# Other byte offsets for the down weights and the hidden tiles of a gated feed-forward kernel

## The chip, the cores and the metric

The kernel runs on one core of one Trainium2 chip. The metric is the device time of one execution in microseconds, the median of several runs; one more execution is recorded by the profiler, and every row below is from that one.

## The reference

Four sequences of 256 tokens with 256 features pass two gated residual blocks. The first mixes tokens through a sparse, symmetrised similarity matrix; the second, where most of the work lies, is a mixture of eight experts and one shared expert:

```python
x = x + tanh(g_xattn) * xattn(ctx, layernorm(x), Wq, Wk, gamma)   # top 30% of a similarity matrix
y = layernorm(x)
combine = top-2 softmax weights of y @ gate_w.T, spread over 8 experts
g = einsum('bsh,ehi->besi', y, w_gate); u = einsum('bsh,ehi->besi', y, w_up)   # 8 experts, 176 wide
moe = einsum('besh,bse->bsh', einsum('besi,eih->besh', silu(g) * u, w_down), combine)
shared = (silu(y @ sw_gate) * (y @ sw_up)) @ sw_down                  # 704 wide
x = x + tanh(g_ffn) * (moe + shared * sigmoid(y @ shared_gate_w))
```

## The kernel before

The 704 shared and 8 x 176 expert columns are laid side by side and cut into 16 whole chunks of 128 hidden columns and a tail of 64. The kernel handles the four sequences one after another (groups g = 0 to 3). In each, nine slots (m = 0 to 8) handle two chunks each, but slot 2 has chunk 4 and the tail, and slot 8 has one chunk; with the slots of all groups counted through, slot s is slot m = s mod 9 of group s div 9.

The order of each engine's work is written out by hand. TensorE's is: `gate_up(s)`, then `down(s - 2)`, then the next slot; the transposes of `comb` stand between the two chunks of slot 2, those of `adj` behind slot 6's work, those of `y` behind `gate_up` of slot 8, and the logits between the two chunks of slot 0. Weights and activations are split in a high and a low part (`w_hi`, `w_lo`, `yT_hi`, `yT_lo`, `h_hi`, `h_lo`), and each product is made of three matmuls: high by high, high by low, low by high.

- In `gate_up` the stationary operand is a 128 x 128 block of `w_hi` or `w_lo` and the moving operand a 128 x 256 block of `yT_hi` or `yT_lo`. A whole chunk has 12 such matmuls, 24 make a slot; the tail has 6.
- In `down` it is the other way round: the stationary operand is a 128 x 128 block of `h_hi` or `h_lo`, and the moving one is 128 x 256 of `w_hi` or `w_lo`. A chunk has 6 such matmuls, 12 make a slot; the tail has 4 (its down weights lie in the second half of its gate and up columns).

A group so has 198 matmuls in `gate_up` and 100 in `down`, the whole kernel 792 and 400. Each matmul has its own load of the stationary operand, which runs while the matmul before it streams.

Weights come in 13 pieces of 1024 columns (`PIECES`), nine of gate and up and four of down weights, through the ring `raw`; ScalarE writes the high part into `w_hi` (line 533) and GpSimd the low part into `w_lo` (line 959), all in the first group. In `w_hi` and `w_lo` the pieces lie in the order in which they come.

The SBUF tiles are placed one behind the other as they are declared. With that, the offset of each operand's first column in its partition, modulo 512 bytes, is in the kernel before: 0 for every block of `w_hi` and `w_lo`, 448 for every block of `yT_hi` and `yT_lo`, 32 for every block of `h_hi` and `h_lo`. A block of 128 columns of 4 bytes is 512 bytes long, so all blocks of a tile have the same offset. The document writes an operand pair as (stationary offset, moving offset): `gate_up` has (0, 448) and `down` has (32, 0).

Of the kernel before, what the change touches and what calls it, by code (L numbers as in the profile page):

```python
# [28 lines left out]
ACT = mybir.ActivationFunctionType  # L29
F32 = mybir.dt.float32  # L30
F32R = mybir.dt.float32r
U32 = mybir.dt.uint32

P = 128
# [21 lines left out]
PIECE = 1024  # L56
PIECES = [("gu", (0, 1)), ("gu", (2, 3)), ("wd", (0, 1, 2, 3)), ("gu", (4, CHUNKS)),
          ("gu", (5, 6)), ("gu", (7, 8)), ("wd", (4, 5, 6, 7)), ("gu", (9, 10)), ("gu", (11, 12)),
          ("wd", (8, 9, 10, 11)), ("gu", (13, 14)), ("wd", (12, 13, 14, 15)), ("gu", (15,))]
# [2 lines left out]
CONST = C_GW + KD * CW  # L62
WCOLS = PIECE * (len(PIECES) - 1) + 512
RING = 5
EARLY = 6
QUIET = 4

# [1 line left out]
WARM_LOAD, WARM_COPY, WARM_CTX, WARM_QK, WARM_SIM, WARM_ROUND, WARM_STATS, WARM_Y = 7, 1, 9, 2, 2, 2, 6, 1  # L69


def place(kind, chunk):

    for n, (what, chunks) in enumerate(PIECES):
        if what == kind and chunk in chunks:
            return n, n * PIECE + chunks.index(chunk) * (512 if kind == "gu" else 256)


def gu_at(chunk):
    return place("gu", chunk)  # L80
# [10 lines left out]
def chunks_of(m):  # L91

    if m < SH_CH // 2:
        return 2 * m, 2 * m + 1
    if m < C_SLOT:
        return SH_CH - 1, CHUNKS
    return tuple(c for c in (2 * m - 1, 2 * m) if c < CHUNKS)


def pieces_in(m):  # L100

    two = C_SLOT - 1
    if m < two:
        return [EARLY + m]
    if m == two:
        return [EARLY + m, EARLY + m + 1]
    return [n for n in (EARLY + m + 1,) if n < len(PIECES)]

# [5 lines left out]
def build(nc, x, qk_in, const, wpack, out):  # L114
# [4 lines left out]
    with ExitStack() as ctx:  # L119
        def sb(name, shape, dt=F32):  # L120
            return ctx.enter_context(nc.sbuf_tensor(name, shape, dt))

        def sem(name):
            return ctx.enter_context(nc.semaphore(name))

        def bank(name):
# [27 lines left out]
        gw = sb("gw", [P, KD, 2 * CW], F32R)  # L154
        shared_w = sb("shared_w", [P, NB, 2])
        raw = sb("raw", [P, RING, PIECE])
        w_hi = sb("w_hi", [P, WCOLS], F32R)
        w_lo = sb("w_lo", [P, WCOLS], F32R)
        sim = sb("sim", [P, NB - 1, 2, NTOK])
        work = sb("work", [P, 2, NTOK])  # L160
        top8 = sb("top8", [P, 2, 8])
# [22 lines left out]
        c_sb = sb("c_sb", [P, 2, NTOK])  # L184
        act_in = sb("act_in", [P, 1])
        act_out = sb("act_out", [P, 1])
        silu_sb = sb("silu_sb", [P, 2, 512])
        h32 = sb("h32", [P, 2, 512])
        h_hi = sb("h_hi", [P, 3, 512], F32R)
# [5 lines left out]
        x_in = [sem(f"x_in{b}") for b in range(NB)]  # L195
        raw_in = [sem(f"raw_in{s}") for s in range(RING)]
        out_sent = sem("out_sent")
# [7 lines left out]
        yhi_done, tdz_done, cT_copied, silu_done, hhi_done, whi_done = (sem(n) for n in (  # L205
            "yhi_done", "tdz_done", "cT_copied", "silu_done", "hhi_done", "whi_done"))
# [72 lines left out]
        def _(sp):  # L279
            def spread_c(b):  # L280

                sp.wait_ge(cT_copied, b + 1)
                if b >= 2:
                    sp.wait_ge(hid_done, C_SLOTS * (b - 1))
                sp.dma_start(c_sb[:, b % 2, :], cT[:, None, :].to_broadcast([E, P // E, NTOK])).then_inc(c_in, 16)
# [4 lines left out]
            for n in range(len(PIECES)):  # L290
                if n == len(PIECES) - 1:
                    spread_c(0)
                if n >= RING:
                    sp.wait_ge(wlo_done, n - RING + 1)
                w = min(PIECE, WCOLS - n * PIECE)
                sp.dma_start(raw[:, n % RING, 0:w], wpack[:, n * PIECE:n * PIECE + w]).then_inc(raw_in[n % RING], 16)
                if n == 0:
# [231 lines left out]
        def _(act):  # L529
            def weights_hi(n):  # L530
                w = min(PIECE, WCOLS - n * PIECE)
                act.wait_ge(raw_in[n % RING], 16 * (n // RING + 1))
                act.activation(w_hi[:, n * PIECE:n * PIECE + w], raw[:, n % RING, 0:w], ACT.Copy).then_inc(whi_done, 1)  # L533

            def copy_q(b):
                act.wait_ge(qk_ready, b + 1)
# [2 lines left out]
            def copy_k(b):  # L539
                act.activation(kT[:, b * NTOK:(b + 1) * NTOK], qk_bank(b)[DC:2 * DC, 0:NTOK], ACT.Copy).then_inc(k_copied, 1)  # L540
# [95 lines left out]
            for b in range(1, NB):  # L636
                copy_q(b)
                copy_k(b)
            for n in range(1, EARLY):
                weights_hi(n)  # L640
# [285 lines left out]
        @block.gpsimd  # L926
        def _(pool):
            def ln1_coefficients(b):

                v = ln1[:, b, :, :]  # L930
                n = 4 * b
                pool.wait_ge(mv1_done, 2 * (b + 1))
                pool.tensor_scalar(v[:, 0, :], mv1[:, b, :, 1], EPS, None, ALU.add).then_inc(ln1_step, 1)
                pool.wait_ge(ln1_step, n + 1)
                pool.tensor_tensor(v[:, 1, :], v[:, 0, :], half_col, ALU.pow).then_inc(ln1_step, 1)
                pool.wait_ge(ln1_step, n + 2)
                pool.tensor_scalar(v[:, 1, :], v[:, 1, :], c_res, None, ALU.mult).then_inc(ln1_step, 1)
                pool.wait_ge(ln1_step, n + 3)
                pool.tensor_scalar(v[:, 2, :], v[:, 1, :], 1.0, None, ALU.add)
                pool.tensor_tensor(v[:, 3, :], v[:, 1, :], mv1[:, b, :, 0], ALU.mult).then_inc(ln1_step, 1)  # L940
                pool.wait_ge(ln1_step, n + 4)
                pool.tensor_scalar(v[:, 3, :], v[:, 3, :], -1.0, None, ALU.mult).then_inc(ln1_done, 1)

            def first_rstd2():
                for r in range(2):
                    pool.wait_ge(var_ready, r + 1)
                    pool.tensor_tensor(rs2[:, 1, r:r + 1], rs2[:, 0, r:r + 1], minus_half, ALU.pow).then_inc(rs2_done, 1)

            def rstd2(b):
                pool.wait_ge(mv2_done, 2 * (b + 1))  # L950
                pool.tensor_scalar(rs2[:, 0, :], mv2[:, :, 1], EPS, None, ALU.add).then_inc(rs2_step, 1)
                pool.wait_ge(rs2_step, b)
                pool.tensor_tensor(rs2[:, 1, :], rs2[:, 0, :], half_col, ALU.pow).then_inc(rs2_done, 1)

            def weights_lo(n):
                w = min(PIECE, WCOLS - n * PIECE)
                cols = slice(n * PIECE, n * PIECE + w)
                pool.wait_ge(whi_done, n + 1)
                pool.tensor_tensor(w_lo[:, cols], raw[:, n % RING, 0:w], w_hi[:, cols].bitcast(F32),  # L959
                                   ALU.subtract).then_inc(wlo_done, 1)  # L960

            def hidden_lo(s):
                cols = NTOK * sum(c < CHUNKS for c in chunks_of(s % SLOTS))
                pool.wait_ge(hhi_done, s + 1)
                pool.tensor_tensor(h_lo[:, s % 3, 0:cols], h32[:, s % 2, 0:cols], h_hi[:, s % 3, 0:cols].bitcast(F32),  # L965
                                   ALU.subtract).then_inc(hlo_done, 1)

            half_col = minus_half.to_broadcast([P, 2])
            pool.dma_start(const_sb[:, :], const).then_inc(const_in, 16)

            pool.wait_ge(tscal_done, 2)
            pool.tensor_scalar(coef[:, 3:4], tscal[:, 2:3], 0.125, 0.125, ALU.mult, ALU.add).then_inc(coef_step, 1)
            pool.tensor_scalar(coef[:, 0:1], tscal[:, 2:3], -0.5, 0.5, ALU.mult, ALU.add).then_inc(coef_step, 1)
            pool.wait_ge(coef_step, 2)
            pool.tensor_tensor(coef[:, 2:3], coef[:, 3:4], tscal[:, 0:1], ALU.mult).then_inc(coef_step, 1)
            pool.tensor_tensor(coef[:, 1:2], coef[:, 0:1], tscal[:, 0:1], ALU.mult).then_inc(coef_step, 1)
            pool.wait_ge(coef_step, 4)
            ln1_coefficients(0)
            gw_in = gw_raw.rearrange("p (k e) -> p k e", k=KD)
            pool.tensor_copy(gw[:, :, 0:CW], gw_in).then_inc(gw_split, 1)  # L980
            pool.wait_ge(gw_split, 1)
            pool.tensor_tensor(gw[:, :, CW:2 * CW], gw_in, gw[:, :, 0:CW].bitcast(F32), ALU.subtract).then_inc(gw_split, 1)
            for n in range(EARLY):
                if n == QUIET:
                    first_rstd2()
                    pool.wait_ge(y_done, 1 + KD)
                weights_lo(n)
            ln1_coefficients(1)
            for s in range(NSLOT):
                g, m = s // SLOTS, s % SLOTS  # L990
                if m == 7 and g + 1 < NB:
                    rstd2(g + 1)
                hidden_lo(s)
                if g == 0:
                    for n in pieces_in(m):
                        weights_lo(n)
                if m == 1 and g >= 1 and g + 1 < NB:
                    ln1_coefficients(g + 1)
# [60 lines left out]
```

## Time and profile before

| what | value |
|---|---|
| median of 3 runs | 176.37 us (175.97 to 177.31) |
| the profiled execution | 177.39 us, its span 175.5 us |
| granted TensorE clock over the span | 1.000 of full speed |

The span runs from the first to the last instruction of the core. In the rows further down, PE is TensorE's matmuls and PEld its loads of stationary operands, DVE is VectorE, ACT is ScalarE and POOL is GpSimd. Matmuls overlap, and their ends are modelled; the distance from one start to the next is the better measure, and the recorded duration is a second one.

### The profile page before, as it was taken

The page shows a single profiled execution, that of the slowest core. Times are in us where ns is not written, and L with a number is a line of the kernel's source. Part 1 is how long each engine was busy: PE and PEld are TensorE (multiplying, and loading weights), DVE is VectorE, ACT ScalarE, POOL GpSimd, SP SyncE. Part 2 cuts the span into 40 slices and gives each one's busy share as a digit, 9 for nine tenths or more (in the row PEclk, how much of TensorE's full clock was granted, in tenths as well). Part 3 has the DMA queues.
Part 4 walks back from the last instruction along what each step waited for, and adds up shares of the span by engine and source line. Part 5 has one row for each costly group of instructions (what it writes and reads, how often), then busy time and mean ns, then how long its engine had stood idle before and what let it go on. Part 6 is the DMA issues. An engine that isn't in the chain of part 4 may idle for free.

```text
span 175.5 us, 3658 instructions
## 1 busy us (share of the span) xinstructions
PE 171.0 (97%) x1343; PEld 156.9 (89%) x1344; DVE 132.8 (76%) x439; ACT 75.4 (43%) x140; POOL 84.6 (48%) x92
## 2 busy tenths in 40 slices
PE   7999999999999999999999999999999999999993
PEld 2434569999999999999999999999999999999993
DVE  0599979998998797999979797999777712433451
ACT  3358924794445444432261734322424234223330
POOL 2463959799999342522234405522352124133231
PEclk9999999999999999999999999999999999999999
DMA  4995471516000000011000000210000002010001
GB/s 132 288 402 221 124 234 40 204 21 189 2 2 6 2 0 4 11 19 62 2 0 2 4 0 0 34 46 13 4 2 0 4 0 29 7 60 0 0 4 60
DMA packets 4882, 9.79 MB, mean 56 GB/s; under 512 B 480, under 2 KB 3120, under 8 KB 4864
## 3 DMA queue, kind: packets, MB, share of 16 engines
q1 hardware_dynamic: 4816, 9.47, 18.2%
q8 instruction: 11, 0.18, 0.4%
q0 software_dynamic: 48, 0.08, 0.1%
q14 instruction: 7, 0.06, 0.1%
HBM read 7.98 MB, written 1.05 MB: 51 GB/s over the span
## 4 chain that ended last, share of the span: by engine, by line
PE 96%; DVE 1%; issue 0%; DVEq 0%; ACT 0%
PE gate L428 27%; PE up L428 25%; PE down L459 8%; PE down L461 8%; PE down L467 8%; PE gate L492 4%; PE up L492 3%; PE down L323 1%; PE up L314 1%; PE misc L393 1%; PE misc L391 1%; PE misc L376 1%; PE misc L368 1%; PE gate L314 1%; PE sim_ps L461 1%; PE misc L323 1%
## 5 line engine op out<-in xcount | busy, mean ns | idle before, releaser
L965 POOL TENSOR_TENSOR h_lo<-h,h_hi 128x512 fp32r<-128x512 f32 (+1 forms) x36 | 42.1, 1171 | 72.8 <-ACT h_hi L625 69.7
L625 ACT ACTIVATE h_hi<-h 128x512 fp32r<-128x512 f32 (+1 forms) x32 | 19.4, 605 | 40.8 <-DVE h L843 34.5
L428 PE MATMUL gate<-yT_hi,w_hi 128*128 128x256 f32 x136 | 35.9, 287 | 0.2
L428 PE MATMUL gate<-yT_hi,w_lo 128*128 128x256 f32 x136 | 34.6, 278 | 0.0
L959 POOL TENSOR_TENSOR w_lo<-raw,w_hi 128x1024 fp32r<-128x1024 f32 (+1 forms) x13 | 29.9, 2312 | 5.1 <-ACT w_hi L533 4.2
L428 PE MATMUL up<-yT_hi,w_hi 128*128 128x256 f32 x128 | 32.3, 277 | 0.0
L428 PE MATMUL up<-yT_hi,w_lo 128*128 128x256 f32 x128 | 32.3, 276 | 0.0
L459 PE MATMUL down<-w_hi,h_hi 128*128 128x256 f32 x125 | 31.8, 283 | 0.0
L461 PE MATMUL down<-w_lo,h_hi 128*128 128x256 f32 x125 | 31.5, 281 | 0.0
L839 DVE TENSOR_TENSOR h<-gate,c_sb 128x512 f32<-128x512 f32 (+1 forms) x24 | 15.4, 641 | 15.1 <-ACT gate L607 14.6
L428 PE MATMUL gate<-yT_lo,w_hi 128*128 128x256 f32 x136 | 26.7, 277 | 0.0
L703 DVE MAX8 top<-work 128x8 f32<-128x256 f32 x70 | 26.1, 414 | 0.2
L428 PEld LDWEIGHTS gate<-yT_hi,w_hi 128*128 128x128 f32 x136 | 25.6, 188 | 0.6 <-issue 0.5
L707 DVE MATCH_REPLACE8 work<-top,work 128x256 f32<-128x256 f32 x64 | 25.7, 408 | 0.0
L428 PEld LDWEIGHTS gate<-yT_hi,w_lo 128*128 128x128 f32 x136 | 25.6, 188 | 0.0
L428 PE MATMUL up<-yT_lo,w_hi 128*128 128x256 f32 x128 | 25.3, 278 | 0.0
L428 PEld LDWEIGHTS up<-yT_hi,w_lo 128*128 128x128 f32 x128 | 24.1, 188 | 0.0
L428 PEld LDWEIGHTS up<-yT_hi,w_hi 128*128 128x128 f32 x128 | 24.0, 188 | 0.0
L607 ACT ACTIVATE gate<-gate 128x512 f32<-128x512 f32 (+1 forms) x24 | 13.1, 546 | 25.0 <-PE up L428 24.9
L461 PEld LDWEIGHTS down<-w_lo,h_hi 128*128 128x128 f32 x125 | 23.5, 188 | 0.0
L459 PEld LDWEIGHTS down<-w_hi,h_hi 128*128 128x128 f32 x125 | 23.5, 188 | 0.0
L428 PEld LDWEIGHTS gate<-yT_lo,w_hi 128*128 128x128 f32 x136 | 20.6, 188 | 0.0
(156 smaller groups left out, 273.6 us busy)
## 6 DMA issues: line engine op xcount, KB each, us to landing
raw<-wpack SPq DMA_DIRECT2D x12, 512.0 KB, 4.3
xs<-x SPq DMA_DIRECT2D x4, 256.0 KB, 7.8
out<-xs SPq DMA_DIRECT2D x8, 128.0 KB, 1.8
c_sb<-cT SPq DMA_DIRECT2D x4, 128.0 KB
raw<-wpack SPq DMA_DIRECT2D x1, 256.0 KB, 3.5
qk_sb<-qk_in SPq DMA_DIRECT2D x1, 192.0 KB, 6.8
qk_sb<-qk_in SPq DMA_DIRECT2D x1, 96.0 KB, 2.5
const_sb<-const POOLq DMA_DIRECT2D x1, 80.0 KB, 3.4
```

Of the source, the lines that this page charges most:

```text
L428: last = pe.matmul(banks[half][s % 2][:, q * NTOK:(q + 1) * NTOK], w[:, wk], y_part[:, g, k * NTOK:(k + 1) * NTOK], start=(y_part is yT_hi ...
L459: pe.matmul(rows_of_sum(r), h_hi[:, s % 3, rows(q, r)], w_hi[:, at:at + D], start=m in (0, C_SLOT) and q == 0 and new_bank, stop=False, sk ...
L461: return pe.matmul(rows_of_sum(r), h_hi[:, s % 3, rows(q, r)], w_lo[:, at:at + D], start=False, stop=chunks[q] == CHUNKS, skip_group_check ...
L467: return pe.matmul(rows_of_sum(r), h_lo[:, s % 3, rows(q, r)], w_hi[:, at:at + D], start=False, stop=m == SLOTS - 1, skip_group_check=True)
L492: pe.matmul(ps[:, :], idle[:, 0:P], idle[:, :], start=True, stop=True)
L607: act.activation(gate_ps[s % 2][:, 0:cols], gate_ps[s % 2][:, 0:cols], ACT.Silu).then_inc(silu_done, 1)
L625: act.activation(h_hi[:, s % 3, 0:cols], h32[:, s % 2, 0:cols], ACT.Copy).then_inc(hhi_done, 1)
L703: dve.max(top8[:, r, :], source(k, r)).then_inc(topk_step, 1)
L707: dve.match_replace(work[:, r, :], top8[:, r, :], source(k, r), -BIG).then_inc(topk_step, 1)
L839: dve.tensor_tensor(h, gate_ps[s % 2][:, 0:cols].rearrange("p (q n) -> p q n", n=NTOK), c_sb[:, g % 2, None, :].to_broadcast([P, cols // N ...
L959: pool.tensor_tensor(w_lo[:, cols], raw[:, n % RING, 0:w], w_hi[:, cols].bitcast(F32), ALU.subtract).then_inc(wlo_done, 1)
L965: pool.tensor_tensor(h_lo[:, s % 3, 0:cols], h32[:, s % 2, 0:cols], h_hi[:, s % 3, 0:cols].bitcast(F32), ALU.subtract).then_inc(hlo_done, 1)
```

## The change

The down pieces get columns of their own behind the nine gate and up pieces, and start 112 columns (448 bytes) further than these end. 16 columns at the end and a tile `h_pad` of 120 columns that nothing uses set where the tiles behind come to lie. `sb_column` says where a piece lies in SBUF; in HBM the pieces lie as before.

```diff
+DOWN_PAD, END_PAD, H_PAD = 112, 16, 120
+GU = [n for n, (what, _) in enumerate(PIECES) if what == "gu"]
+WD = [n for n, (what, _) in enumerate(PIECES) if what == "wd"]
+DOWN_AT = PIECE * (len(GU) - 1) + 512 + DOWN_PAD
+W_SB = DOWN_AT + PIECE * len(WD) + END_PAD
+
+def sb_column(n):
+    return PIECE * GU.index(n) if n in GU else DOWN_AT + PIECE * WD.index(n)
...
-            return n, n * PIECE + chunks.index(chunk) * (512 if kind == "gu" else 256)
+            return n, sb_column(n) + chunks.index(chunk) * (512 if kind == "gu" else 256)
...
-        w_hi = sb("w_hi", [P, WCOLS], F32R)
-        w_lo = sb("w_lo", [P, WCOLS], F32R)
+        w_hi = sb("w_hi", [P, W_SB], F32R)
+        w_lo = sb("w_lo", [P, W_SB], F32R)
...
+        sb("h_pad", [P, H_PAD])
         silu_sb = sb("silu_sb", [P, 2, 512])
...
-                act.activation(w_hi[:, n * PIECE:n * PIECE + w], raw[:, n % RING, 0:w], ACT.Copy).then_inc(whi_done, 1)
+                act.activation(w_hi[:, sb_column(n):sb_column(n) + w], raw[:, n % RING, 0:w], ACT.Copy).then_inc(whi_done, 1)
...
-                cols = slice(n * PIECE, n * PIECE + w)
+                cols = slice(sb_column(n), sb_column(n) + w)
```

The instructions of every engine, their order, sizes and waits are the same in both kernels; only addresses differ. Modulo 512 bytes the changed kernel has 0 for the gate and up blocks (the tail's down weights, which lie among them, too), 448 for the down blocks of the 16 whole chunks, 448 for `yT_hi` and `yT_lo`, and 0 for `h_hi`, `h_lo`, `h32` and `silu_sb`. So `gate_up` keeps (0, 448), `down` has (0, 448) too, and the 16 `down` matmuls of the tail have (0, 0).

## Rows read from the trace of the kernel before

**Rows 1.** The page: busy time, granted clock, and the chain that ended last.
```profile
PE 171.0 (97%) x1343; PEld 156.9 (89%) x1344; DVE 132.8 (76%) x439; ACT 75.4 (43%) x140; POOL 84.6 (48%) x92
...
PEclk9999999999999999999999999999999999999999
...
PE 96%; DVE 1%; issue 0%; DVEq 0%; ACT 0%
```

**Rows 2.** Who PE waited for, over the whole span.
```profile
PE gate L492 <- DVE act_in L884: 1.2, 1, 1.2
PE gate L492 <- issue: 0.2, 1, 0.2
```

**Rows 3.** Timeline of PE, slots 5 and 6: start, length, instruction, count.
```profile
48.15 0.28 PE L459 MATMUL down<-w_hi,h_hi 128*128 128x256 f32 x1
...
49.09 0.64 PE L467 MATMUL down<-w_hi,h_lo 128*128 128x256 f32 x4
49.56 0.28 PE L428 MATMUL gate<-yT_hi,w_hi 128*128 128x256 f32 x1
...
50.03 0.28 PE L428 MATMUL up<-yT_hi,w_hi 128*128 128x256 f32 x1
...
50.71 0.28 PE L428 MATMUL up<-yT_lo,w_hi 128*128 128x256 f32 x1
...
52.30 0.28 PE L459 MATMUL down<-w_hi,h_hi 128*128 128x256 f32 x1
```

**Rows 4.** Recorded durations by line: ns, least, median and most.
```profile
L428 PE MATMUL up<-yT_hi,w_lo x128: 276/276/281, 27.3 to 168.4; 128*128 128x256 f32 x128
...
L459 PE MATMUL down<-w_hi,h_hi x125: 277/281/364, 35.9 to 171.8; 128*128 128x256 f32 x125
...
L461 PE MATMUL down<-w_lo,h_hi x125: 277/281/285, 36.0 to 171.9; 128*128 128x256 f32 x125
...
L467 PE MATMUL down<-w_hi,h_lo x117: 277/280/285, 36.8 to 172.0; 128*128 128x256 f32 x117
```

**Rows 5.** Timeline of PE, the last three calls of down.
```profile
168.94 0.28 PE L459 MATMUL down<-w_hi,h_hi 128*128 128x256 f32 x1
...
172.38 0.28 PE L467 MATMUL sim_ps<-w_hi,h_lo 128*128 128x256 f32 x1
```

**Rows 6.** Timeline of PE, slot 7, behind the transposes of adj.
```profile
53.72 0.60 PE L368 MATMUL misc<-const_sb,adj 128*128 128x128 f32 x4
...
54.27 0.28 PE L428 MATMUL gate<-yT_hi,w_lo 128*128 128x256 f32 x1
...
56.98 0.28 PE L459 MATMUL down<-w_hi,h_hi 128*128 128x256 f32 x1
```

**Rows 7.** Timeline of PE, slot 11, behind the transposes of comb.
```profile
71.52 0.38 PE L400 MATMUL misc<-const_sb,comb 128*8 128x128 f32 x2
...
71.86 0.28 PE L428 MATMUL gate<-yT_hi,w_lo 128*128 128x256 f32 x1
...
72.45 0.28 PE L459 MATMUL down<-w_hi,h_hi 128*128 128x256 f32 x1
```

**Rows 8.** Timeline of PE, slot 9: the logits and the chunk behind them.
```profile
63.05 0.25 PE L393 MATMUL misc<-gw,yT_lo 128*128 128x10 f32 x1
...
63.72 0.25 PE L393 MATMUL misc<-gw,yT_lo 128*128 128x10 f32 x1
...
64.04 0.28 PE L428 MATMUL gate<-yT_hi,w_lo 128*128 128x256 f32 x1
...
65.29 0.28 PE L459 MATMUL down<-w_hi,h_hi 128*128 128x256 f32 x1
```

**Rows 9.** Timeline, the last weight piece on POOL and slot 8's start on PE.
```profile
55.28 1.32 POOL L959 TENSOR_TENSOR w_lo<-raw,w_hi 128x512 fp32r<-128x512 f32 x1
...
58.41 0.29 PE L428 MATMUL gate<-yT_hi,w_hi 128*128 128x256 f32 x1
```

More of the change, by code:

```diff
@@ L1025 @@
         for c in chunks:
-            at = place(kind, c)[1]
+            n, col = place(kind, c)
+            at = n * PIECE + col - sb_column(n)
             if c == CHUNKS:
```

## The prediction

> **What bounds the kernel now.** I read the page first. TensorE is busy for 97% of the span, at full clock in every slice, and the chain that ended last is 96% TensorE [rows 1]. The list of PE's waits holds 1.4 us in all, at the very start [rows 2]. So the end is set by how many matmuls there are and by the distance from one start to the next; everything else runs beside them. The change leaves the number alone, so only the distance is left to look at.
>
> I took that from the timeline. The reader should count starts, not lengths, since the recorded lengths overlap. In slot 5 the twelve matmuls of `down` go from 48.15 to 49.56 us, and in slot 6 from 52.30 to 53.72 (where the transposes begin) [rows 3, 6]: 1.41 and 1.42 us, some 118 ns each. The 29 distances of the last calls, 168.94 to 172.38, give 118.6 ns [rows 5]. In `gate_up` of slot 6 the six from 50.03 to 50.71 are 113.3 ns apart [rows 3]. The shapes are the same, 128 x 128 stationary and 128 x 256 moving, and both streams run without a gap, yet `down` pays 5 ns more for each matmul. The recorded durations agree: their median is 276 ns in the up product and 280 to 281 in the three lines of `down` [rows 4].
>
> What differs between the two? Not the clock, not the sizes, not a wait. `down` writes other PSUM banks, takes its stationary side from tiles that ScalarE and GpSimd have just written, and has the operand pair (32, 0) where `gate_up` has (0, 448). The change gives `down` exactly `gate_up`'s pair and alters nothing else.
>
> There is one place where (0, 448) is not fast. Behind the transposes of `adj` the gate and up matmuls of slot 7 need 54.27 to 56.98 us for 23 distances, 117.8 ns each [rows 6], and behind the transposes of `comb` the five distances from 71.86 to 72.45 are 118 ns [rows 7]. The same instructions on the same offsets thus know two paces, about 113.3 and 118 ns, and which they take depends on what ran before; the slow one lasted for a whole slot. Behind the logits the pace is fast: 64.04 to 65.29 for eleven distances, 113.6 ns [rows 8].
>
> **The change part by part.** *The offsets of down.* Of 400 `down` matmuls 384 go from (32, 0) to (0, 448). If they take `gate_up`'s common pace, each saves 118.2 - 113.3 = 4.9 ns, and 384 x 4.9 = 1.88 us, all on the path, since PE never waits. The bounds: the closest spacing of any stationary load of this size is that of the logits, 63.05 to 63.72 for six, 111.7 ns [rows 8], which would make it 384 x 6.5 = 2.5 us. At the other end the longest normal duration among `down` rows is 285 ns, 4 more than the median [rows 4], a loss of 1.5 us. I take 1.88, because the pair is the very one of the gate and up rows.
>
> *The tail.* 16 `down` matmuls go from (32, 0) to (0, 0), a pair that no row shows. At 5 ns either way that is 0.08 us; I take nothing and keep it for the range.
>
> *The entry into gate_up.* Behind `down` the first gate matmuls are not yet fast: 49.56 to 50.03 is 0.47 us for four distances, where four at 113.3 make 0.45 [rows 3], so some 0.017 us is lost per entry. Some 30 of the 36 slots are entered straight from `down`. With one pair throughout I expect nothing to settle any more, and take 30 x 0.017 = 0.5 us; between 0 and 0.8.
>
> *The slots behind transposes.* They have (0, 448) before and after, and stay at 118 ns. I take nothing.
>
> *The writers and readers of the moved tiles.* ScalarE, GpSimd and VectorE now write and read at other offsets. Even some per cent on them is hidden: PE's list of waits holds nothing of theirs [rows 2]. What could come late is a weight piece, since a faster PE asks for it sooner. The last low part is there at 55.28 + 1.32 = 56.60 us, and the slot that needs it starts at 58.41 [rows 9]: 1.8 us to spare, while by then six calls of `down` have saved at most 6 x 12 x 6.5 ns = 0.47 us. No new wait.
>
> The sum is 1.88 + 0.5 = 2.4 us, from 177.39 us of the profiled execution, 1.35%. On the median of 176.37 us this gives 174.0 us. What lies outside the span, 1.9 us, is not touched.
>
> A rule speaks against all of this. The Trainium skill, page "TensorE: Matmul & The Clock Gate", section "Part 2: What happens when you issue a matmul", says that TensorE has two independent SBUF read ports, one for the moving operand and one for the load of weights, so that loading the next tile's weights takes no read bandwidth from the running matmul. By that rule the offsets of the pair could not matter, and the sum would be 0 instead of 2.4 us. The trace doesn't refute it by itself, for it shows two paces at one pair, but the 5 ns between two streams of the same shapes must come from something.
>
> **The rivals.** *First, the slow pace is carried on.* Today each `down` has another pair than the gate and up matmuls around it, and a stretch of 118 ns ends with it. With one pair throughout, a stretch that starts slow behind the transposes might stay slow until something of another kind comes: the tail's four at (0, 0), or the logits, behind which the pace is fast [rows 8]. Then in each of three groups 48 gate and up matmuls of slots 3 and 4 and 24 of slots 8 and 0 change from 113.3 to 118, 72 x 4.6 = 0.33 us, in the last group 48, 0.22 us; together 1.2 us lost. Of `down`, 42 matmuls in each of the three groups and 66 in the last gain 4.9 ns, 0.94 us, and some 16 entries 0.3 us. The result is no change, 176.4 us. For it: slot 7 holds its 118 ns for 23 distances with no sign of returning. Against it: nothing in the rows shows that it lasts over a semaphore wait and a change of tiles.
>
> *Second, slower.* The same mechanism without the resets: the fast pace may be reached only because `down`, with its other pair, shifts the beat of loads against matmuls before each `gate_up`. Uniform offsets would take that shift away, and from the first transposes of `comb` on all would run at 118 ns. `down` then gains nothing, and some 640 gate and up matmuls (792 less 72 in the three slots 7, 20 in the tails and 60 ahead of those transposes) go from 113.3 to 118 ns and lose 4.6 each, 2.9 us: 179.3 us. It decides if neither logits nor tail bring the fast pace back. Against it: behind the logits, with no `down` between, it is there [rows 8].
>
> *Third, the offsets are not the cause.* `down` would be slow by its PSUM banks or its freshly written tiles, and the time stays 176.4 us. The rule of the Trainium skill given above ends in this case. Against it: gate and up products change bank every few matmuls too and keep 113.3 ns; and the pace of 118 ns is reached by gate and up matmuls whose tiles were written long before [rows 6].
>
> **How the numbers follow.** The forecast, `down` at the pace of `gate_up`, gets 0.55; its own range is 173.3 (2.5 + 0.5 + 0.08 us saved) to 174.8 (`down` alone, partly at the slow pace behind transposes). The carried slow pace gets 0.20 and offsets without effect 0.15, both at 176.4; the slower case 0.10 at 179.3. About 1%, 1.8 us, is what a measurement of this kernel can tell from no change, so faster is 0.55, no change 0.35, slower 0.10. The range from 173.3 to 176.7 leaves out the slower case, and some of the runs of the unchanged ones.
>
> **What would show it.** In the changed profile the median recorded duration of lines 459, 461 and 467 should fall from 281 to 276 ns, twelve `down` matmuls should take 1.36 instead of 1.42 us, and the first gate matmuls behind a `down` should be 113.3 ns apart at once. Slot 7 should keep 118 ns. If `gate_up` of slots 3, 4 and 8 shows 281 ns, the first rival holds; if `down` stays at 281 while `gate_up` keeps 276, the third. The prediction is wrong if the pair isn't what sets the pace, or if the pace that a stream starts with outlives the change of tiles.

## The result and the profile after

Over 18 runs each, the changed kernel has a median of 175.47 us against 176.44 us; the ratio, without the runs that lie more than 1.5% above the fastest of their kernel, is 0.9936, with a 95% interval of 0.9913 to 0.9958. It is 0.6% faster, some 1.1 us, less than half of the 2.4 us that were forecast, and inside what was called no change. That the median lies within the stated 173.3 to 176.7 us is no merit of the sum: it lies above the forecast's own range, which ended at 174.8, and below the 176.4 of the rivals.

The recorded execution of the changed kernel, 177.37 us, is one of the longer ones; its first gate matmul starts 1.25 us later than before's, ahead of all matmuls whose offsets changed. Such shifts are no matter of this change: in all fifteen traces of this document the time is the start of the first gate matmul, which lies anywhere from 25.2 to 28.1 us, plus the time from there to the last `down` matmul, plus 4.9 to 5.0 us. So traces are compared from the first gate matmul on. The timeline of TensorE shows, for the kernel before, the first gate matmul of each of the four groups (the end of `down` is in [rows 5]):

```profile
26.86 0.36 PE L428 MATMUL gate<-yT_hi,w_hi 128*128 128x256 f32 x1
...
61.66 0.28 PE L428 MATMUL gate<-yT_hi,w_hi 128*128 128x256 f32 x1
...
98.22 0.28 PE L428 MATMUL gate<-yT_hi,w_hi 128*128 128x256 f32 x1
...
134.79 0.28 PE L428 MATMUL gate<-yT_hi,w_hi 128*128 128x256 f32 x1
```

and for the changed kernel (its lines are 13 further down: `gate_up` 441, `down` 472, 474 and 480), with group 1 from the tail's gate matmuls in slot 11 to the start of slot 15:

```profile
28.11 0.36 PE L441 MATMUL gate<-yT_hi,w_hi 128*128 128x256 f32 x1
...
55.41 0.28 PE L441 MATMUL gate<-yT_hi,w_lo 128*128 128x256 f32 x1
...
58.02 0.28 PE L472 MATMUL down<-w_hi,h_hi 128*128 128x256 f32 x1
...
62.74 0.28 PE L441 MATMUL gate<-yT_hi,w_hi 128*128 128x256 f32 x1
...
72.82 0.28 PE L441 MATMUL gate<-yT_hi,w_lo 128*128 128x256 f32 x1
...
73.41 0.28 PE L472 MATMUL down<-w_hi,h_hi 128*128 128x256 f32 x1
...
74.82 0.28 PE L441 MATMUL gate<-yT_hi,w_hi 128*128 128x256 f32 x1
...
77.65 0.28 PE L472 MATMUL down<-w_hi,h_hi 128*128 128x256 f32 x1
...
82.60 0.28 PE L472 MATMUL down<-w_hi,h_hi 128*128 128x256 f32 x1
...
83.07 0.29 PE L441 MATMUL gate<-yT_hi,w_hi 128*128 128x256 f32 x1
...
83.54 0.28 PE L441 MATMUL up<-yT_hi,w_hi 128*128 128x256 f32 x1
...
85.81 0.28 PE L472 MATMUL down<-w_hi,h_hi 128*128 128x256 f32 x1
...
87.17 0.28 PE L441 MATMUL gate<-yT_hi,w_hi 128*128 128x256 f32 x1
...
98.97 0.28 PE L441 MATMUL gate<-yT_hi,w_hi 128*128 128x256 f32 x1
...
135.19 0.28 PE L441 MATMUL gate<-yT_hi,w_hi 128*128 128x256 f32 x1
...
172.43 0.28 PE L480 MATMUL sim_ps<-w_hi,h_lo 128*128 128x256 f32 x1
```

From the first gate to the last `down` matmul the kernel before takes 172.38 - 26.86 = 145.52 us, the changed one 144.32: 1.20 us less. Groups 1 and 2 take 36.23 and 36.22 us instead of 36.56 and 36.57.

The reader should divide these rows by the number of matmuls. At the end of the excerpt `down` takes 85.81 to 87.17 for twelve, 113.3 ns each: that is what the change was to bring [rows 3]. But behind the transposes of `comb` the tail's gate matmuls run at 118 ns (72.82 to 73.41, five), as they did before [rows 7], and now everything behind them does too: `down` 73.41 to 74.82, slot 12 from 74.82 to 77.65 (24 matmuls, 117.9 ns), its `down`, slot 13 and half of the next `down`, 77.65 to 82.60 (42 matmuls, 117.9 ns), where the tail's four stand. Behind these four the stream needs four distances to settle (83.07 to 83.54, 117.5 ns), and from 83.54 to 85.81 it is fast, 113.5 ns. Slot 7, which was slow [rows 6], is fast: 55.41 to 58.02 for 23, 113.5 ns.

The durations by line (least, median, most) show a median of 276 ns for `down`, in the line below and in its two others, where before it was 280 to 281 [rows 4]; that the median fell does not say that all did.

```profile
L474 PE MATMUL down<-w_lo,h_hi x125: 276/276/283, 37.3 to 172.0; 128*128 128x256 f32 x125
```

Group 0 has two waits that the kernel before doesn't have. The list of PE's waits does not hold them, since the recorded lengths overlap; the starts show them. First the kernel before, with the low part of the weight piece for slot 4 and the transposes of `y`; then the changed kernel, with slot 4's start and the row that makes `y` (two halves) beside them:

```profile
39.02 2.42 POOL L959 TENSOR_TENSOR w_lo<-raw,w_hi 128x1024 fp32r<-128x1024 f32 x1
...
59.80 0.60 PE L376 MATMUL misc<-const_sb,y 128*128 128x128 f32 x4
```

```profile
40.29 2.42 POOL L972 TENSOR_TENSOR w_lo<-raw,w_hi 128x1024 fp32r<-128x1024 f32 x1
...
42.60 0.34 PE L441 MATMUL gate<-yT_hi,w_hi 128*128 128x256 f32 x1
42.77 0.28 PE L441 MATMUL gate<-yT_hi,w_lo 128*128 128x256 f32 x1
...
60.27 0.74 DVE L793 TENSOR_SCALAR y<-xs,mv,rs 128x256 f32<-128x256 f32 x2 [0.65 <-POOL rs L966]
...
60.75 0.76 PE L389 MATMUL misc<-const_sb,y 128*128 128x128 f32 x4
```

Before, the low part was there at 41.44 us, 0.04 us ahead of slot 4's start at 41.48. In the changed kernel it came at 42.71, while slot 4 began at 42.60: its second matmul starts 173 instead of 113 ns behind the first, and all of slot 4 and the six `down` matmuls behind it run at 118 ns. The transposes of `y` begin before its second half is there (61.01 us) and stand 160 to 165 ns apart instead of 109, some 0.18 us in all; the stream behind them is fast.

### The profile page after: what moved, and what is told of

Same layout as the page of the kernel before. It is cut to its first block, busy times and chain, and to the rows that moved or that the text cites. A ratio compares the mean times of both kernels' runs of the same rounds, so it can differ in the third digit from the quotient of the medians.

```text
span 175.6 us, 3659 instructions
## 1 busy us (share of the span) xinstructions
PE 171.2 (98%) x1344; PEld 156.0 (89%) x1344; DVE 132.7 (76%) x439; ACT 75.4 (43%) x140; POOL 84.6 (48%) x92
## 4 chain that ended last, share of the span: by engine, by line
PE 96%; DVE 1%; issue 0%; DVEq 0%; ACT 0%
PE gate L441 27%; PE up L441 25%; PE down L472 8%; PE down L474 8%; PE down L480 8%; PE gate L505 4%; PE up L505 3%; PE down L336 1%; PE up L327 1%; PE gate L327 1%; PE misc L406 1%; PE misc L389 1%; PE misc L404 1%; PE misc L381 1%; PE misc L336 1%; PE sim_ps L480 1%
## 5 line engine op out<-in xcount | busy, mean ns | idle before, releaser
L472 PE MATMUL down<-w_hi,h_hi 128*128 128x256 f32 x125 | 31.1, 280 | 0.0
L474 PE MATMUL down<-w_lo,h_hi 128*128 128x256 f32 x125 | 30.9, 278 | 0.0
L441 PE MATMUL up<-yT_lo,w_hi 128*128 128x256 f32 x128 | 25.2, 277 | 0.0
```

Of the source, the lines that this page charges most:

```text
L441: last = pe.matmul(banks[half][s % 2][:, q * NTOK:(q + 1) * NTOK], w[:, wk], y_part[:, g, k * NTOK:(k + 1) * NTOK], start=(y_part is yT_hi ...
L472: pe.matmul(rows_of_sum(r), h_hi[:, s % 3, rows(q, r)], w_hi[:, at:at + D], start=m in (0, C_SLOT) and q == 0 and new_bank, stop=False, sk ...
L474: return pe.matmul(rows_of_sum(r), h_hi[:, s % 3, rows(q, r)], w_lo[:, at:at + D], start=False, stop=chunks[q] == CHUNKS, skip_group_check ...
```

## The experiments

Theory 1: the difference of the two offsets (stationary minus moving, modulo 512 bytes) sets which paces a stream of matmuls can have; at 64, the difference of (0, 448), there are two, and a stream keeps the one that it has until something of another kind comes between. The rivals: an absolute offset counts, or the slow slots are slow for a reason of their own. The first seven runs ask which offsets count, the last six who sets and ends the slow pace. Each of the first seven kernels has a single execution, of which the trace is read; the last six have 6 to 12, and their ratio is to runs of the kernel before on the same chip. "Stretch" is the time from the first gate to the last `down` matmul.

### Which offsets count

**Half of the change each.** In one kernel only the hidden tiles move to 0 (`DOWN_PAD, END_PAD = 0, 0`), in the next only the down weights move to 448 (no `h_pad`).

> Hidden tiles at 0, down weights at 0, so down has (0, 0), gate and up keep (0, 448). Theory 1, the difference of the two offsets sets the pace: (0, 0) is neither 64 as in the gate and up products nor 32 as in the old down; the tail's few matmuls at (0, 0) in the changed kernel needed 114 to 120 ns, so down stays at 117 to 120 ns and the median recorded duration at 281. Rival 2a, the stationary block must start at a multiple of 64 bytes: down at 113.3 ns. Rival 2b, the moving block must start at 448: down at 118.

> Hidden tiles at 32 as before, down weights at 448: down has (32, 448). Theory 1: the difference is 96, a new one, and down is not at the 113.3 ns of the gate and up products unless 96 happens to be as good as 64. Rival 2b, the moving block at 448 is what counts: 113.3 ns. Rival 2a, the stationary start at 32 is what costs: 118 ns as before.

Neither half gains anything: stretches of 145.65 and 145.59 us, against 145.52 before. The durations of `down` rise, first (0, 0), then (32, 448):

```profile
L480 PE MATMUL down<-w_hi,h_lo x117: 281/283/283, 38.1 to 173.4; 128*128 128x256 f32 x117
```

```profile
L471 PE MATMUL down<-w_hi,h_hi x125: 277/283/365, 34.9 to 170.9; 128*128 128x256 f32 x125
```

Both settle at 120 ns a matmul. So neither a stationary start at 0 nor a moving start at 448 is enough: both rivals 2a and 2b fall.

**The same difference at other offsets.** Hidden tiles at 64 and down weights at 0 (`DOWN_PAD, END_PAD, H_PAD = 0, 0, 8`); and a pad of 64 bytes that moves all operands of `gate_up` and `down`.

```diff
+        sb("w_pad", [P, 16])
         w_hi = sb("w_hi", [P, W_SB], F32R)
```

> Hidden tiles at 64, down weights at 0 in the columns behind the others: down has (64, 0), the tail's down too. Theory 1: the difference is 64 as in the gate and up products, so down runs at 113.3 ns in the same stretches as in the changed kernel and at 118 in the slow ones; and since now the tail's down has the same difference too, the slow stretch that begins behind the transposes of comb in slot 2 doesn't end in the middle of slot 2's down but goes on to the transposes of adj, some 70 matmuls longer at 4.6 ns, 0.3 us per group more than in the changed kernel. Rival 2b: down at 118 throughout. Rival 2a: down at 113.3, and no longer slow stretch.

> A pad of 64 bytes ahead of w_hi moves all operands of gate_up and down by 64: (64, 0) for all but the tail's down, which has (64, 64). Differences are those of the changed kernel, 64 and 0. If only the difference of the offsets counts, every slot has the pace that it has in the changed kernel, 113.3 or 118 ns in the same places, and from the first gate matmul to the last down matmul it takes 144.3 us. If the absolute offsets count, (64, 0) needs 118 ns everywhere as in the run with the hidden tiles at 64, and the stretch takes 147 us or more.

The first is a miss for theory 1 as it stood: `down` at (64, 0) runs at 118 ns in every slot, never at 113.3 (median 281 in all three lines; stretch 145.36 us). The second tells why that isn't the whole answer: with (64, 0) everywhere both paces are there, as with (0, 448). Timeline of the second kernel, the `down` behind slots 5 and 14:

```profile
49.36 0.28 PE L473 MATMUL down<-w_hi,h_hi 128*128 128x256 f32 x1
...
50.77 0.28 PE L442 MATMUL gate<-yT_hi,w_hi 128*128 128x256 f32 x1
...
86.11 0.28 PE L473 MATMUL down<-w_hi,h_hi 128*128 128x256 f32 x1
...
87.47 0.28 PE L442 MATMUL gate<-yT_hi,w_hi 128*128 128x256 f32 x1
```

`down` takes 1.41 us in one place and 1.36 in the other, 117.5 and 113.3 ns. So the paces go with the difference, and which of the two a stream takes goes with what it comes from: in the kernel with (64, 0) for `down` alone each entry from `gate_up`, whose pair is another one, ended in the slow pace. The stretch is 145.19 us, between the two expectations: the slow pace stands in other places than in the changed kernel, behind the logits of groups 0, 1 and 3 too.

**Other differences.** All moving tiles at 256 (`DOWN_PAD, END_PAD, H_PAD = 64, 64, 40` and 80 columns ahead of `yT_hi`); only the down weights at 480 (`120, 8, 120`); only these at 384 (`96, 32, 120`).

> yT at 256 and the down weights at 256, stationary blocks at 0: (0, 256) for all but the tail's down at (0, 0). A new difference. If the two streams disturb each other when they come to the same place modulo 512 bytes, half of that apart should be as far as they get: one pace of 111.7 to 113.3 ns and no slow one, some 143 us from the first gate to the last down matmul. If 448 is special, 117 to 120 ns and 147 us or more.

> The changed kernel with the down weights at 480 instead of 448: down has (0, 480), the difference 32 of the kernel before, whose pair is (32, 0); gate and up keep (0, 448). If only the difference sets the pace, down runs at the 118.3 ns of the kernel before with its mixed distances of 115 to 123, gate and up settle to 113.3 behind each down, and from the first gate to the last down matmul it takes 145.5 us. If the stationary start at 32 was what cost, down runs at 113 to 115 ns and the stretch takes 144 us or less.

> The changed kernel with the down weights at 384: down has (0, 384), difference 128, not tried so far. Differences 0, 96 and 256 gave 120 ns, 32 a mixed 118, 64 the pair of paces 113.3 and 118. If 64 is the only good one, down runs at 120 ns and the stretch takes 146 us; if distances beyond 32 bytes are good in steps of 64, 113.3.

At (0, 256) the `gate_up` and `down` matmuls all settle at 120 ns, and the stretch takes 149.99 us:

```profile
L442 PE MATMUL up<-yT_hi,w_lo x128: 277/283/283, 26.3 to 171.8; 128*128 128x256 f32 x128
```

My idea that half of 512 keeps two streams furthest apart is wrong. At (0, 480) `down` has the mixed distances of the kernel before, whose pair (32, 0) has the same difference: a mean distance of 118.1 against 118.3 ns, and 280 ns again:

```profile
L474 PE MATMUL down<-w_lo,h_hi x125: 277/280/285, 35.0 to 172.3; 128*128 128x256 f32 x125
...
L441 PE MATMUL up<-yT_hi,w_lo x128: 276/281/281, 26.3 to 168.7; 128*128 128x256 f32 x128
```

But the second line is a miss: the gate and up matmuls, still at (0, 448), are now mostly slow, and the stretch is 146.92 us instead of 145.5. What a `down` of difference 32 leaves behind is not always the fast pace. At (0, 384) `down` needs 119 ns on average, no good either (146.05 us).

### Who sets the slow pace, and who ends it

**The tail at 480.** The tail's weights get an offset of their own, so that its six gate matmuls right behind the transposes have (480, 448), and its four `down` matmuls (0, 480).

```diff
+TAIL_PAD, TAIL_PIECE = 120, 3
...
-            return n, sb_column(n) + chunks.index(chunk) * (512 if kind == "gu" else 256)
+            return n, sb_column(n) + chunks.index(chunk) * (512 if kind == "gu" else 256) + TAIL_PAD * (chunk == CHUNKS)
```

> The changed kernel, but the tail's gate, up and down weights start at 480 instead of 0: its six gate matmuls behind the transposes of comb have (480, 448), its down matmuls (0, 480), both with the difference 32 of the old down. Nothing else differs. Theory 1: the slow beat that the transposes leave is broken by the six tail matmuls, down and the gate and up products of slots 3 and 4 run at 113.3 ns, which they enter after some five matmuls: 78 matmuls by 4.6 ns in each of three groups and some 30 in the first, 1.2 us less than the changed kernel, 174.0 to 174.4 us. Rival: the pace of 118 ns belongs to those slots or to what the transposes left in the array, and stays through the tail: the time of the changed kernel, 175.1 to 175.5 us.

Ratio 0.9965 (0.9937 to 0.9994), no gain over the changed kernel. In group 1 the timeline shows why:

```profile
76.93 0.28 PE L448 MATMUL gate<-yT_hi,w_hi 128*128 128x256 f32 x1
...
79.65 0.28 PE L479 MATMUL down<-w_hi,h_hi 128*128 128x256 f32 x1
...
80.80 0.28 PE L448 MATMUL gate<-yT_hi,w_hi 128*128 128x256 f32 x1
...
83.63 0.28 PE L479 MATMUL down<-w_hi,h_hi 128*128 128x256 f32 x1
```

In groups 1 to 3 the stream is fast behind the six, where it was slow in the changed kernel: slot 13, 76.93 to 79.65, is at 113.3 ns. But then the tail's own `down`, four matmuls inside the one that begins at 79.65, turned the fast stream slow: slot 14, 80.80 to 83.63, needs 117.9 ns, and so it goes on to the next transposes. In the last group it went on to the end. Four matmuls of another pair can start a slow stretch as well as end one. So can the six: in group 0 the stream was fast ahead of the transposes of `comb`, as in the other groups, and yet from the `down` at 34.94 us to the next transposes all runs at 118 ns.

**All at (0, 448), and the tail's gate at 480 alone.** In one kernel the tail's down weights move to 448 and its gate weights stay at 0, so that `gate_up` and `down` have a single pair throughout; in the other the gate weights are at 480 and the down weights at 448.

```diff
+    return [(0, 512, at), (512, 768, at + 512 + TAIL_GATE_PAD), (768, 1024, at + 768 + TAIL_DOWN_PAD)]
```

> The tail's gate and up weights at 0, its down weights at 448: (0, 448) for every single matmul of gate_up and down. Theory 1: nothing ends the slow pace behind the transposes of comb any more before the next transposes, so in addition to the changed kernel the rest of slot 2's down, slots 5 and 6 and the down of slots 3 and 4 run at 118 ns, some 76 matmuls by 4.6 ns, 0.35 us in each of groups 1 and 2 (36.57 us each), and in the last group all the rest, some 200 matmuls or 0.9 us: 176.3 to 176.8 us, no gain over the kernel before. Rival, uniform offsets are simply best: 174.9 or less.

> The tail's gate and up weights at 480, its down weights at 448, everything else as in the changed kernel (piece 3 is written by three instructions instead of one on ScalarE and GpSimd). So the only pair besides (0, 448) is (480, 448) in the tail's six gate matmuls. Theory 1, a pace is kept as long as the pair is the same, and another pair sets it anew: those six end the slow pace that the transposes of comb leave, as in the run with 480 for the whole tail, and the tail's down no longer brings it back. From group 1 on every slot runs at 113.3 ns; groups 1 and 2 take 35.85 us instead of 36.2, the time is 173.8 to 174.3 us, the 174.0 that was forecast. Rival, the slow pace comes back by itself (waits, other transposes): 175 us or more.

With one pair throughout the gain is gone: ratio 0.9985 (0.9941 to 1.0028), group 2 takes 36.52 us, and group 1, which came in slow from a pause ahead of the transposes of `y`, 37.06. Slot 23 of group 2, the one behind the tail's `down`, is where it differs from the changed kernel; it stays slow, 24 matmuls in 2.82 us:

```profile
117.69 0.28 PE L450 MATMUL gate<-yT_hi,w_hi 128*128 128x256 f32 x1
...
120.51 0.28 PE L481 MATMUL down<-w_hi,h_hi 128*128 128x256 f32 x1
```

The other kernel reaches a ratio of 0.9914 (0.9873 to 0.9954), with runs from 173.78 to 176.64 us. Its recorded execution has both in one trace:

```profile
56.43 0.28 PE L450 MATMUL gate<-yT_hi,w_hi 128*128 128x256 f32 x1
...
57.99 0.76 PE L398 MATMUL misc<-const_sb,y 128*128 128x128 f32 x4
...
58.73 0.28 PE L483 MATMUL down<-w_lo,h_hi 128*128 128x256 f32 x1
...
60.02 0.28 PE L450 MATMUL gate<-yT_hi,w_hi 128*128 128x256 f32 x1
...
97.10 0.28 PE L450 MATMUL gate<-yT_hi,w_hi 128*128 128x256 f32 x1
...
132.95 0.28 PE L450 MATMUL gate<-yT_hi,w_hi 128*128 128x256 f32 x1
```

Group 2, 97.10 to 132.95, takes 35.85 us, all at the fast pace but the six. Group 1, 60.02 to 97.10, takes 37.08, since it came in slow: the twelve matmuls from 56.43 us need 1.36 us, but the transposes of `y` begin only 1.56 us later, at 57.99. TensorE had come 0.2 us before the first half of `y` was there. That the transposes then took 0.76 us is not what counts, for they did so in the changed kernel too (60.75), without such a pause ahead, and the stream behind them was fast. `down` behind that pause has 1.29 us for eleven distances from 58.73, 117 ns, and this time the six tail matmuls did not end it.

**Difference 0 for the tail's gate.** The tail's weights at 448 (`TAIL_PAD = 112`), so its six gate matmuls have (448, 448).

> The changed kernel with the tail's gate, up and down weights at 448: its six gate matmuls have (448, 448), difference 0, its down matmuls (0, 448) like all others. In every trace so far a run of matmuls at difference 0 is followed by the fast pace, whatever pace it began with; difference 32 was not so sure. Theory 1: the six tail matmuls end the slow pace that the transposes of comb leave and any that was carried into slot 2 from before, the tail's down changes nothing, and from slot 2 on each group stays fast unless a pause of PE sets the slow pace: groups 1 and 2 take 35.85 us, the time is 173.7 to 174.3 us, 1.1 to 1.4% below the kernel before, with fewer runs at 175 to 176 than the kernel with 480 and 448. Rival, the slow pace comes back at once: 175.1 or more.

A plain miss: ratio 1.0024 (0.9989 to 1.0059), groups 1 and 2 take 36.73 us. The six leave the stream slow in every group, also where it came in fast, and as nothing breaks it any more the slow stretch is longer than in the changed kernel. My rule that any run at difference 0 ends in the fast pace was read from longer runs, which had settled at 120 ns before they ended, while these six have not. But the tail's four of the changed kernel had not settled either and did end it, so why the six don't is open.

**Twelve at difference 0, then without the tail's four.** In one kernel the down weights of chunks 0 and 1 go back to 0, so that the twelve `down` matmuls behind the tail's gate have (0, 0). The other has the tail's down weights at 448 as well.

```diff
+    return DOWN_AT + PIECE * WD.index(n) - DOWN_PAD * (n == FIRST)
...
+    cut = {FIRST: 512, TAIL_PIECE: 768}.get(n)
+    return [(0, w, at)] if cut is None else [(0, cut, at), (cut, w, at + cut + DOWN_PAD)]
```

> The changed kernel with the down weights of chunks 0 and 1 alone back at 0: the down of slot 0, which follows the transposes of comb and the tail's gate matmuls, has (0, 0) for its 12 matmuls; all else as in the changed kernel. In the run with (0, 0) everywhere twelve such matmuls settled at 120 ns and the gate matmuls behind them were fast each time, also behind the slow tail. Theory 1, the slow pace is only carried on and twelve matmuls at (0, 0) end it: slots 3 and 4, 48 gate and up matmuls, and the 18 down matmuls between run at 113.3 ns instead of 118, 0.30 us less in groups 1 and 2 against some 0.05 us that the twelve and the entry behind them cost: 35.95 to 36.0 us a group, 174.0 to 174.6 us. Rival, that the slots behind the transposes are slow for a reason of their own: 36.25 us a group and 175.1 to 175.5 us.

> The kernel with chunks 0 and 1 of the down weights back at 0, and the tail's down weights, which there had (0, 0) and turned a fast stream slow, at 448: its four matmuls have (0, 448) like their neighbours (two pieces are written by two instructions each on ScalarE and GpSimd). Theory 1: the twelve at (0, 0) end the slow pace behind the transposes of comb, and nothing sets it again before the next such transposes but a pause of PE: some 76 matmuls of each group by 4.6 ns less than with the tail at 0, 35.9 to 35.95 us in groups 1 and 2, 34.0 in group 3; the undisturbed runs at 173.9 to 174.3 us, what the prediction had forecast for the changed kernel. Rival, a stream of one pair drifts into the slow pace by itself: 36.2 us a group and 175.1 us or more.

The first gains nothing (0.9975, 0.9933 to 1.0017; groups 36.25 and 36.27 us), but not for the rival's reason:

```profile
78.87 0.28 PE L448 MATMUL gate<-yT_hi,w_hi 128*128 128x256 f32 x1
...
81.59 0.28 PE L479 MATMUL down<-w_hi,h_hi 128*128 128x256 f32 x1
...
82.73 0.28 PE L448 MATMUL gate<-yT_hi,w_hi 128*128 128x256 f32 x1
...
85.56 0.28 PE L479 MATMUL down<-w_hi,h_hi 128*128 128x256 f32 x1
```

The twelve made the next slots fast (slot 13, 78.87 to 81.59, 113.3 ns). Then the tail's four at (0, 0), which end a slow stretch in the changed kernel, began one here: slot 14 needs 82.73 to 85.56, 117.9 ns. What had been gained ahead of the tail was lost behind it.

The last kernel takes those four away too. Its timeline, the first gate matmul, the starts of groups 1 to 3, group 1 at the same place, and the end:

```profile
25.39 0.36 PE L451 MATMUL gate<-yT_hi,w_hi 128*128 128x256 f32 x1
...
60.16 0.28 PE L451 MATMUL gate<-yT_hi,w_hi 128*128 128x256 f32 x1
...
80.22 0.28 PE L451 MATMUL gate<-yT_hi,w_hi 128*128 128x256 f32 x1
...
82.94 0.28 PE L482 MATMUL down<-w_hi,h_hi 128*128 128x256 f32 x1
...
96.09 0.28 PE L451 MATMUL gate<-yT_hi,w_hi 128*128 128x256 f32 x1
...
132.01 0.28 PE L451 MATMUL gate<-yT_hi,w_hi 128*128 128x256 f32 x1
...
168.96 0.28 PE L490 MATMUL sim_ps<-w_hi,h_lo 128*128 128x256 f32 x1
```

Slot 14 (80.22 to 82.94) is at 113.3 ns now, groups 1 and 2 take 35.93 and 35.92 us, the stretch, 25.39 to 168.96, is 143.57 us, and the time is 174.18 us against 176.17 for the kernel before: ratio 0.9867, 0.9797 to 0.9937. It is the fastest by its median of all that ran, and comes to the 174.0 us that were forecast for the changed kernel, although 48 of its `down` matmuls are back at (0, 0). With six runs the interval is wide; the stretch is the firmer number, 1.95 us below before's where the forecast had 2.4. The rest stands in group 0, where a late weight piece delays slot 4 by 0.04 us and 106 matmuls from 39.94 to 52.46 us run at 118 ns: 0.47 us. What lay between forecast and result was thus mainly the carried slow pace.

## Why the prediction was wrong

**What bounds the kernel**: right. TensorE's stream sets the end in every run: its stretch lies between 143.57 and 149.99 us with the same matmuls in the same order, and the time is this stretch and the start ahead of it.

**The cause of the 5 ns**: right in kind. The third rival, offsets without effect, falls with the kernel at (0, 256), whose gate and up matmuls need 120 ns instead of 113.3. The Trainium skill, page "TensorE: Matmul & The Clock Gate", section "Part 2: What happens when you issue a matmul", says that loading the next tile's weights takes no read bandwidth from the running matmul. As the prediction used that rule, the stretches would all have been equal, and they differ by up to 6.42 us. The runs show that the offsets count, and by their difference; where loads and matmuls meet they don't show.

**The step that failed** is the term of 384 x 4.9 ns together with the words on the entry, "with one pair throughout I expect nothing to settle any more", and on the slots behind transposes, "they ... stay at 118 ns. I take nothing". I took the fast pace for a property of the pair. It is a state of the stream: the old `down`, with its other pair, had been ending the slow pace in each slot, and the change took that away: in the changed kernel the stretch behind the transposes of `comb` stays at 117.9 ns up to the tail's `down`. This was the first rival, at a chance of 0.20, and the trace had shown its ground (23 distances at 118 ns with no return). The forecast lost in groups 1 and 2, by the rows above: 30 `down` matmuls at 118 instead of 113.3 ns (12, 12 and 6), 0.15 us; 48 gate and up matmuls of slots 3 and 4, 0.22 us. It won 0.09 us in slot 7, which became fast. 0.61 us expected for such a group (96 x 4.9 ns and eight entries of 0.017 us) less 0.28 is 0.33 us; measured 0.33 and 0.35. The last group, which has no transposes of `adj` to win at, lost 0.37 us.

**The first rival** was too dark on the second place: it let the stretch behind the transposes of `adj` be slow too. In this trace a fast stream came into the transposes of `adj` and `y` and went on fast behind them, so in groups 1 to 3 only the stretch from `comb` to the tail cost anything, and the result came out about halfway between rival and forecast. That the tail's four at (0, 0) would end it was right for this kernel, though not as a rule.

**The second rival**, all slow from the first transposes of `comb` on, 179.3 us: not seen. Even in the kernel with the single pair throughout, where no tail ends the slow pace, the stream is fast again behind the transposes of `y` at 95.55 us, and its ratio of 0.9985 is the no change of the first rival.

**No new wait**: wrong, and the second step that failed. The prediction checked the last weight piece alone, with its 1.8 us to spare. The piece for slot 4 had 0.04 us, and came late; `y` came late too. In the recorded run of the changed kernel the two waits cost 0.06 and 0.18 us, and the slow pace in slot 4 and its `down`, 30 matmuls, 0.14 us. Less the 0.09 us won in slot 7 that is 0.29 us, and with 0.28, 0.28 and 0.37 us of the other groups 1.22 us of the forecast's 2.4 are lost, which leaves 1.2; the stretch got 1.20 us shorter. In two variants, the single pair throughout and the one with 480 and 448, TensorE paused 0.2 us ahead of the transposes of `y`, and the whole of group 1 ran slow behind that. Whether such waits come and go from one execution to the next is not shown, since only one run of each kernel has a trace.

**Open**: what decides which pace a disturbance leaves. Six matmuls at (480, 448) gave fast from one entry and slow from another, four at (0, 0) turned slow into fast and fast into slow. A wait of 0.06 us turned slot 4 slow in the changed kernel, and one of 0.08 us at the same place (39.78 us, 195 ns between two starts) left it fast in the kernel with 480 and 448. The recorded lengths of the loads don't settle it: their median in `down` is 188 ns before and after the change, and 192 at (0, 256) in line 481. One sign goes with the pace. In the fourteen traces whose `gate_up` has the difference 64, the first two gate matmuls behind the logits, and those behind the transposes of `adj`, start 200 to 207 ns apart; at 205 to 207 the stream was fast in all 63 cases, at 200 to 204 slow in 26 of 35. A few ns at the entry thus go with the pace that follows; what sets them no run shows.

## What to carry to other kernels

Where matmuls follow each other without a gap, compare their distances between streams of the same shape, and look at the offsets of stationary and moving operand modulo 512 bytes: here the worst difference costs 6% against the best. Before uniform offsets are counted as a gain, look for the same pair at two paces in the trace; if there are two, ask what ends the slow one today, since the piece that is to be sped up may be it. Some matmuls of another pair can be put where transposes leave the stream slow, and none where it is fast: here twelve at difference 0 made the stream fast in all four groups, and six left it slow. And a stream that gets faster asks for every one of its inputs earlier: look for the one with the least time to spare, not for the last.

## What the runs showed of the hardware that was not expected

- The distance at which 128 x 128 by 128 x 256 matmuls in fp32r settle from start to start, by stationary minus moving offset modulo 512 bytes: 0: 120 ns; 32: a repeating mix of 115 to 123, mean 118.2; 64: 113.3 or 117.8; 96: 120; 128: a mix with mean 119; 256: 120. Both members of a difference that were tried, (32, 0) and (0, 480), (0, 448) and (64, 0), gave the same paces.
- At 64 both paces held over long stretches, over semaphore waits that were already met, over changes of tile and of PSUM bank: in the last group from the `down` behind the transposes of `comb` to the end, over 230 matmuls, at 117.8 ns in the kernel with the single pair (144.55 to 171.76 us) and at 113.3 ns in the one with 480 and 448 (143.64 to 169.82). Transposes, waits from 0.04 us on, or as few as four matmuls of another pair could change it; the four did so in either direction.
- ScalarE, VectorE and GpSimd, working beside it, left no mark on the distances: 113.3 ns holds in the changed kernel from 37.16 to 42.60 us, where they are busy for 5.03, 5.33 and 5.44 of 5.44 us.
